# The last sum of each quantized weight unit made by an adding DMA

**Profile.** The page is one execution under the profiler, slowest core; times in us unless marked ns, Lnnn a source line. Parts: engine busy times, 40 slices in busy tenths (PEclk is TensorE's granted clock), DMA queues, the critical chain, the costliest instruction groups (busy, mean ns, idle before and its releaser), DMA issues.

```text
span 155.5 us, 2159 instructions; the slowest of 8 cores (149.1 to 155.5 us)
## 1 busy us (share of the span) xinstructions
PE 114.0 (73%) x786; PEld 71.3 (46%) x786; DVE 122.2 (79%) x223; ACT 79.3 (51%) x122; POOL 23.6 (15%) x31
## 2 busy tenths in 40 slices
PE   0003939996834376797789899359998999999970
PEld 0002629976312032212223333138998789788630
DVE  0513658966982997999999699779999998978961
ACT  3005617548707225866665614579987874533000
POOL 3450000000753910360000002200000000000130
PEclk9999999999985559569978999857999999999998
DMA  4999999857797808059993000000000000000003
GB/s 106 130 71 268 275 234 246 193 161 171 130 184 244 135 2 135 2 93 164 150 205 69 4 0 0 0 0 0 0 4 2 4 0 0 0 4 0 0 0 105
DMA packets 7559, 13.57 MB, mean 87 GB/s; under 512 B 933, under 2 KB 3300, under 8 KB 7294
## 3 DMA queue, kind: packets, MB, share of 16 engines
q0 software_dynamic: 3264, 6.29, 26.0%
q1 hardware_dynamic: 4286, 7.16, 17.3%
HBM read 18.49 MB, written 1.19 MB: 127 GB/s over the span
## 4 chain that ended last, share of the span: by engine, by line
PE 38%; DVE 26%; DMA 19%; SPq 6%; ACT 5%; issue 4%; POOL 1%; ACTq 0%
PE ps L692 12%; DMA wq_s<-in_wq 12%; PE ps L786 7%; PE ps L893 6%; DMA kst<-k_dram 5%; PE ps L685 3%; DVE qd L458 3%; DVE qd L450 3%; PE ps L774 3%; DVE mx L575 3%; ACT big L367 3%; DVE qd L485 3%; DMA k_dram<-kstage 2%; DVE qd L489 2%; SPq L227 2%
## 5 line engine op out<-in xcount | busy, mean ns | idle before, releaser
L333 ACT ACTIVATE qa<-w_ffn 128x1024 bf16<-128x1024 bf16 x24 | 25.1, 1053 | 21.1 <-DMA w_ffn<-in_w_all 21.1
L342 ACT ACTIVATE qs<-ps 128x1024 bf16<-128x1024 f32 x24 | 24.5, 1022 | 12.1 <-PE ps L685 11.7
L685 PE MATMUL ps<-qa,block 128*128 128x512 bf16 x48 | 17.2, 446 | 17.1 <-ACT qa L333 14.3
L692 PE MATMUL ps<-ctx_s,w_ffn 128*128 128x200 f16 x256 | 24.8, 256 | 0.4 <-DVE big L640 0.4
L692 PEld LDWEIGHTS ps<-ctx_s,w_ffn 128*128 128x128 bf16 x256 | 23.0, 101 | 2.9 <-issue 0.7
L753 PE MATMUL ps<-kst,qst 101*100 101x361 f16 x32 | 9.5, 398 | 10.5 <-DVE mx L575 4.8
L575 DVE TENSOR_REDUCE mx<-ps 100x2 f32<-100x722 f32 x16 | 13.5, 901 | 4.5 <-PE ps L753 4.4
L485 DVE TENSOR_TENSOR qd<-qa,qs 128x1024 bf16<-128x1024 bf16 x24 | 16.4, 683 | 0.0
L489 DVE TENSOR_TENSOR qd<-qd,qs 128x1024 bf16<-128x1024 bf16 x24 | 16.4, 682 | 0.0
L450 DVE SCALAR_TENSOR_TENSOR qd<-w_ffn,qd 128x512 uint32<-128x512 uint32 x24 | 16.4, 682 | 0.0
L458 DVE TENSOR_TENSOR qd<-qd,w_ffn 128x1024 bf16<-128x1024 bf16 x24 | 16.4, 682 | 0.0
(11 more groups left out here) (66 smaller groups left out, 147.8 us busy)
## 6 DMA issues: line engine op xcount, KB each, us to landing
w_ffn<-in_w_all POOLq DMA_DIRECT2D x12, 512.0 KB, 12.0
ctx_s<-in_ctxT SPq DMA_DIRECT2D x2, 722.0 KB, 12.7
wq_s<-in_wq SPq DMA_DIRECT2D x1, 1024.0 KB, 18.1
wo_s<-in_wo SPq DMA_DIRECT2D x1, 1024.0 KB, 8.8
qst<-q_dram SPq DMA_DIRECT2D x6, 100.0 KB, 3.5
kst<-k_dram SPq DMA_DIRECT2D x6, 90.2 KB, 4.8
xs<-in_x SPq DMA_DIRECT2D x2, 200.0 KB
q_dram<-qstage SPq DMA_DIRECT2D x2, 200.0 KB, 3.0
```

The costliest lines, as they stand in the source:

```text
L333: A(qa[:, u % RING, :], w_ffn[:, u, :], ACT.Abs, scale=2.0).then_inc(abs_done, 1)
L342: A(qs[:, u % RING, :], ps_scale, ACT.Copy).then_inc(scale_done, 1)
L685: last = nc.tensor.matmul(ps[:, e, :], block64[:, :], qa[:, u % RING, e * 512:(e + 1) * 512], start=True, stop=True)
L692: last = nc.tensor.matmul(dst, left, right, start=(i == 0), stop=(i == len(pairs) - 1))
```

**Old kernel.**

- time, median of 3 runs: 157.2 us (157.17 to 157.21)
- the profiled execution: 157.28 us
- its span, slowest core: 155.5 us (cores 149.1 to 155.5)
- TensorE busy: 114.0 us, 73%
- VectorE busy: 122.2 us, 79%
- ScalarE busy: 79.3 us, 51%
- GpSimd busy: 23.6 us, 15%
- VectorE last sums (L464): 20 of 684 ns
- GpSimd last sums (L278): 4 of 2110 ns

**Task.**

```python
def ternary_quant(w_fp32, g=64):
    w = w_fp32.astype(jnp.bfloat16)
    w_g = w.reshape(-1, g)
    scale = jnp.clip(jnp.mean(jnp.abs(w_g), axis=-1, keepdims=True), 1e-08, None)
    q = jnp.clip(jnp.round(w_g / scale), -1, 1)
    w_hat = (q * scale).reshape(w.shape)
    return w + jax.lax.stop_gradient(w_hat - w)

# attention: x (16,100,512), ctx (16,361,512), 16 query heads, 4 key/value heads of 32
Q = (layernorm(x) @ Wq).reshape(b, 100, G, Hpg, 32) / math.sqrt(32)
K = (ctx @ Wk).reshape(b, 361, G, 32)
V = (ctx @ Wv).reshape(b, 361, G, 32)
w = jax.nn.softmax(Q K + m * rel, axis=-1)        # masked keys get the lowest float
x = x + (w V) @ Wo
# feed-forward: w_gate_up (4096, 512), w_proj (512, 2048)
gate, up = jnp.split(layernorm(x) @ ternary_quant(w_gate_up).T, 2, axis=-1)
h = jax.nn.silu(gate) * up
x = x + rms_norm(h) @ ternary_quant(w_proj).T
```

**Change tried.** Every last sum but that of unit 23 becomes a DMA issued by GpSimd that adds `qd` into `w_ffn`. Unit 23 stays with VectorE. Each slot of the ring has a semaphore of its own, on which TensorE and the reuse of the ring wait. GpSimd issues the adds of units 0 to 2 before it waits for the reads of queries and keys, unit 3 behind the sixth fetch, units 4 to 11 behind the last fetch, and the others around its small normalization work, in the order of the units.

```diff
--- before.py
+++ after.py
@@ -33,8 +33,8 @@
 NU = NM + NM * D // UNIT
 PROJ_LAG = 2
 RING = 6
-POOL_UNITS = 4
 EARLY = 2
+DVE_TAIL = 1
 LOOK = 2
 
 ZS = 256.0
@@ -178,8 +178,8 @@
             "pv_done sums_done pv_out st_ps rs_done rb_ps o_done wo_ps x1_done")
         abs_done, sum_ps, scale_done, guard_done, above_done = many(
             "abs_done sum_ps scale_done guard_done above_done")
-        kept_done, signed_done, less_done, w_early, w_ready = many(
-            "kept_done signed_done less_done w_early w_ready")
+        kept_done, signed_done, less_done, w_ready = many(
+            "kept_done signed_done less_done w_ready")
         gu_ps, sil_done, h_done, sq_done, rms_ps, msq_done, rinv_done = many(
             "gu_ps sil_done h_done sq_done rms_ps msq_done rinv_done")
         hh_done, hl_done, proj_ps, y_done = many("hh_done hl_done proj_ps y_done")
@@ -188,6 +188,7 @@
             for n in "x_ld ctx_ld krow_ld qaux_ld q_wr k_wr q_rd k_rd m_rd y_st".split())
         wq_ld, wk_ld, wv_ld, wo_ld = many("wq_ld wk_ld wv_ld wo_ld")
         raw_ld = [sem(f"raw_ld{i}") for i in range(NU // 2)]
+        w_acc = [sem(f"w_acc{r}") for r in range(RING)]
 
         block = ctx.enter_context(nc.Block())
 
@@ -275,8 +276,7 @@
             def add(u):
 
                 pool.wait_ge(less_done, u + 1)
-                nc.gpsimd.tensor_tensor(w_ffn[:, u, :], w_ffn[:, u, :], qd[:, u % RING, :], ALU.add
-                                        ).then_inc(w_early, 1)
+                pool.dma_start(w_ffn[:, u, :], qd[:, u % RING, :], accum_op=ALU.add).then_inc(w_acc[u % RING], 16)
 
             nc.gpsimd.memset(minus_half[:, :], -0.5).then_inc(set_done, 1)
             nc.gpsimd.memset(onesf[:, :], 1.0).then_inc(set_done, 1)
@@ -300,20 +300,26 @@
                 fetch(i)
 
 
+            for u in range(DVE_AT["rows"] - 2):
+                add(u)
             for b in range(B):
                 pool.wait_ge(q_rd[b], 48)
                 pool.wait_ge(k_rd[b], 48)
                 fetch(2 * EARLY + b)
-                pool.wait_ge(max_done, 1)
-                for u in range(b * POOL_UNITS // B, (b + 1) * POOL_UNITS // B):
-                    add(u)
+            add(DVE_AT["rows"] - 2)
             for b in range(B):
                 pool.wait_ge(m_rd[b], 32)
                 fetch(2 * EARLY + B + b)
             for i in range(2 * EARLY + 2 * B, NU // 2):
                 fetch(i)
+            for u in range(DVE_AT["rows"] - 1, DVE_AT["o1"] - 1):
+                add(u)
             rstd_of(2)
+            for u in range(DVE_AT["o1"] - 1, DVE_AT["x1"] - 1):
+                add(u)
             rstd_of(3)
+            for u in range(DVE_AT["x1"] - 1, NU - DVE_TAIL):
+                add(u)
             pool.wait_ge(msq_done, 1)
             nc.gpsimd.tensor_tensor(rinv[0:SQ, :], msq[0:SQ, :], minus_half[0:SQ, 0:B], ALU.pow
                                     ).then_inc(rinv_done, 1)
@@ -459,16 +465,13 @@
 
             def ready(u):
 
-                if POOL_UNITS <= u < NU:
+                if NU - DVE_TAIL <= u < NU:
                     dve.wait_ge(less_done, u + 1)
                     V.tensor_tensor(w_ffn[:, u, :], w_ffn[:, u, :], qd[:, u % RING, :], ALU.add).then_inc(w_ready, 1)
 
             def added(u):
 
-                if u < POOL_UNITS:
-                    dve.wait_ge(w_early, u + 1)
-                else:
-                    dve.wait_ge(w_ready, u - POOL_UNITS + 1)
+                dve.wait_ge(w_acc[u % RING], 16 * (u // RING + 1))
 
             def quant_to(end):
 
@@ -855,10 +858,10 @@
 
             def weights(u):
 
-                if u < POOL_UNITS:
-                    pe.wait_ge(w_early, u + 1)
+                if u < NU - DVE_TAIL:
+                    pe.wait_ge(w_acc[u % RING], 16 * (u // RING + 1))
                 else:
-                    pe.wait_ge(w_ready, u - POOL_UNITS + 1)
+                    pe.wait_ge(w_ready, u - NU + DVE_TAIL + 1)
 
             def gate_up(m):
                 weights(gate_unit(m))
```

**Effect.** The edit cost 6.1% of the run time.

The changed kernel took 167.26 us (median of 4 runs, 165.26 to 172.61) beside 157.19 us for the kernel before; the ratio is 1.0607, with a 95% interval of 1.0511 to 1.0702. Every ratio here is of the means of fast runs alone, three of these four; in the slow one, of 172.61 us, the cores of one die show a lower clock. The changed kernel is 6% slower, outside the predicted range. The profiled execution took 165.26 us, with spans of 154.1 to 163.0 us on the eight cores. It is the quickest of the four, 8.0 us above the profiled execution of before, so the trace accounts for about 8 of the 10 us between the medians.

What follows compares the result with a forecast made beforehand. VectorE was taken as full from 65 to 85 and 105 to 125 us, TensorE as pacing from 118.4 to 142.3, then VectorE again. Sum: 157.2 - 2.5 + 2.3 + 1.0 = 158.0 us, range 154.0 to 162.5.

Steps and rivals of the forecast that it cites:

- a saving of 2.5 us by the last gate product: Chain from 94 to 118 us: five VectorE adds leave, 3.0 us, less about half a microsecond at unit 10.
- a loss of 2.3 us at the end: After the last gate product: 3.4 + 4.2 + 3.7 = 11.3 us with unit 22's add by DMA, where it was 9.0.
- 1.0 us lost early: From 20 to 40 us: three 256 KB adds enter while DMA engines are 82% busy; about 1.0 us lost.
- half a microsecond: At unit 10: its buffer waits for unit 4's DMA, queued behind six fetches; about half a microsecond lost.
- the estimate: At the end: unit 22's 256 KB add by DMA takes 4.2 us, estimated from reads and fetches of other sizes.
- One premise: GpSimd's four adds of 2.1 us, which leave, were said to have held nobody up.
- slow in itself: Rival in the experiments: adding DMAs are slow in themselves, so their order is of no matter; no chance given.
- a stall of the ring of scratch tiles: Slow case: if adds take longer than VectorE's 2.9 us for a unit, the ring of six stalls; above 161 us.
- general traffic: Rival in the experiments: the adding DMAs' traffic slows the others, so the order is of no matter; no chance given.

**Why the prediction was wrong.**

The prediction was 158.0 us, in a range of 154.0 to 162.5, as a saving of 2.5 us by the last gate product, a loss of 2.3 us at the end, and 1.0 us lost early; 167.3 us was measured.

**The main cause.** The kernel is slower because the DMA that adds unit 4 is put on the same software queue behind five weight fetches of 512 KB. It landed 16 us after its issue, where an add with an idle queue took 3.3 us. Unit 10 can't be compared until that add has landed, so VectorE stood still for 3.2 to 6.1 us on every core, and the attention's output product on TensorE behind it was late. With the same adding DMAs, five of them only placed between the fetches, the wait was gone and the ratio to the kernel before fell from 1.0607 to 1.0148. The Trainium skill, in "DMA: Bandwidth & Descriptors", section "Two DMAs through the same engine are not ordered", has descriptors of one queue of one engine start in order; the landing times of 16 and 3.3 us agree.

**The step that failed: what the wait costs.** The prediction saw this queue. It had the fetches done at about 84 us and VectorE ready for unit 10 at 80.4; the add landed at 84.3. These two times lie 3.6 us apart, but it put the net cost at half a microsecond and gave no reason for so little, and it had no term for slower products behind the wait. What the wait cost, as a mean of the cores, was 3.0 us until VectorE scaled the first entry's output, and 2.1 us more until it scaled the second's. In between TensorE runs the output products: it had been idle for 1.6 to 5.5 us, and its eight products took 5.1 to 6.6 us where they took 3.6. On the slowest core the granted clock was 1.00 over these products before and 0.55 in the changed kernel. Less the 0.6 us of one VectorE add that was gone, the last normalized rows came 4.5 us late. With the order mended these products took 3.60 us on all cores, on the slowest at clock 1.00 and in heavier DMA traffic (205 GB/s for 94), so it is the clock and not the traffic. The Trainium skill, "TensorE: Matmul & The Clock Gate", section "Part 1: The HAM clock gate", has the array's clock set by how busy the array has been; the idle stretch and the fall behind it agree.

**The saving was mis-sized too.** Five VectorE adds between 94 and 118 us of the chain of waits were counted at 0.6 us each, 3.0 us saved. The chain has them at 0.5 to 0.6 us, 2.8 us in all. With the five adds placed between the fetches and unit 22 summed by VectorE, so that both losses were gone, the way from the second entry's output to the end of the last gate product was 1.2 us shorter in the mean (48.7 for 49.9 us), and the whole took 1.0030 of the time before (0.9959 to 1.0100). The add ahead of the normalization gave its 0.6 us; the other four gave 0.6 us together. The chain named VectorE there, but from 105 to 145 us TensorE on the slowest core was busy for 39.60 of 40 us before, and for 40.00 with the adds gone, while VectorE went from 37.8 to 33.4 us. Two engines were nearly full together, and the chain shows only the one that ended last at each step. In the trace of the kernel before TensorE was busy for all 10 us from 105 to 115 us; that row should have cut the term (start and end us, length, busy us of TensorE, its weight loads, VectorE, ScalarE and GpSimd, granted clock, DMA share, GB/s):

```profile
105.00:115.00 10.00, 10.00 (x101) 9.12 (x100) 10.00 (x22) 9.50 (x15) 0.00 (x0) 0.91 0.00 0
```

**The end.** The cause was right and the term too small: 2.3 us forecast, 3.0 us measured as a mean (mean square to last residual: 3.8 us before, 6.0 to 7.7 after). The DMA was quicker than the estimate, 3.3 us from the start of its issue for 4.2. The last two projections behind it took 3.66 us on four cores, as the forecast had them, and 5.3 us on the other four, the slowest among them, where the clock was 0.68. So the wait is 2.2 us of the loss on every core, and the clock 1.7 us more on half of them. Summing unit 22 on VectorE gave the 3.8 us back, and 1.5 points of the ratio.

**The early adds.** One microsecond was put on three adds between 20 and 40 us. Against the kernel before, nothing was lost by 60 us, on the mean of the cores. Of the experiments, the three kernels with early adds by DMA reached that point 0.5 to 0.9 us later than the one in which GpSimd's arithmetic made the first four sums again. That one took 0.9979 of the time before, for 1.0030, with intervals that overlap, so the net cost is not settled. One premise was wrong: GpSimd's four adds were said to have held nobody up, but a small cast of VectorE in the chain of waits took 3.52 us beside two of them and 0.28 us without. Nothing was gained by that, as the transfer of the row maxima behind it then took 5.5 to 6.4 us for 1.7. VectorE's timeline in the kernel before has the cast:

```profile
50.81 3.52 DVE L582 CAST mrow<-mc 16x100 f16<-16x100 f32 x1
```

**Rivals.** The adding DMA isn't slow in itself: ten of them between 100 and 150 us landed in 3.3 to 4.0 us, less than the 5.6 us that TensorE takes for two gate blocks there, and none but the last was waited for. The prediction had a time above 161 us for the case that adds took longer than VectorE's 2.9 us for a unit, by a stall of the ring of scratch tiles. They did take longer and the time was above 161, but the ring stalled at one unit only, behind the fetches; that agreement is luck. That the loss is general traffic falls with the kernel in which only the order of adds and fetches was changed, as it moves the same bytes.

**What to carry to other kernels.**

A small dependent DMA goes on a queue in the order in which it is needed, not behind a burst of prefetches: here a few lines of order were worth 4.6% of the time. When a delay leaves TensorE idle, reckon that what follows may run at the lower clock too, as here 3.6 us became up to 6.6. Before counting work taken off the engine in the chain, look at the busy time of the next engine in the same stretch: at 39.6 of 40 us nearly nothing is to be had.

**What the hardware showed that was not expected.**

- An adding DMA of 256 KB within SBUF took 3.3 to 4.0 us from issue to landing with the queues otherwise idle. GpSimd spent 0.85 us on issuing one, where its arithmetic for the same sum takes 2.1 us.
- A VectorE cast of 16x100 took 3.52 us when it met two GpSimd sums of 128x1024, and 0.28 us without them; with the sums put back it was 3.52 us again. The tensor reduction of VectorE ahead of it, which ran beside the first of the sums, kept its 0.9 us. The Trainium skill, "SBUF — State Buffer", section "Who interferes with whom", has a cast able to contend with GpSimd for a shared pair of ports, the later of the two being blocked for the whole instruction, and a reduction never; both agree here.
- The length of an idle stretch didn't tell what came behind it. In the two kernels in which VectorE waited for unit 4's add, the changed one and the same with unit 22 summed by VectorE, TensorE was idle for 1.2 to 5.5 us ahead of the output products, and they took 5.1 to 6.7 us for 3.6 on all 16 cores. In the two kernels that summed unit 22 by DMA, changed and reordered, the same 2.2 us of idle stood ahead of the last projections on all 16 cores, and only five of them took 5.3 us for 3.7.
